# W1's high part times the input's high and low parts in one 512-column matmul, with the halves added on VectorE

**Profiler page.** The page is one execution under the profiler, slowest core; times in us unless marked ns, Lnnn a source line. Parts: engine busy times, 40 slices in busy tenths (PEclk is TensorE's granted clock), DMA queues, the critical chain, the costliest instruction groups (busy, mean ns, idle before and its releaser), DMA issues.

```text
span 164.4 us, 2321 instructions; the slowest of 8 cores (163.5 to 164.4 us)
## 1 busy us (share of the span) xinstructions
PE 155.3 (94%) x824; PEld 126.4 (77%) x824; DVE 92.7 (56%) x266; ACT 71.2 (43%) x154; POOL 42.9 (26%) x73
## 2 busy tenths in 40 slices
PE   2988999999999999999999999999999999999990
PEld 2976436687328998976999998898899899899970
DVE  2878995889577689996496276332131111442053
ACT  3385437887116774560546492432123222222210
POOL 2360854000600865333144330000000094000011
PEclk9999988888888888888888888888888888888888
DMA  7899999999999922970500000000000400021003
GB/s 120 235 305 309 364 327 339 330 296 338 336 327 353 291 60 68 319 191 4 124 0 4 0 0 0 0 0 4 0 0 1 64 4 0 0 92 37 0 0 128
DMA packets 6539, 22.07 MB, mean 134 GB/s; under 512 B 768, under 2 KB 2560, under 8 KB 4736
## 3 DMA queue, kind: packets, MB, share of 16 engines
q1 hardware_dynamic: 6384, 21.80, 43.5%
q10 hardware_dynamic: 144, 0.13, 0.2%
HBM read 20.87 MB, written 1.05 MB: 133 GB/s over the span
## 4 chain that ended last, share of the span: by engine, by line
PE 89%; DMA 4%; DVE 3%; SPq 1%; ACT 1%; issue 1%; ACTq 0%
PE bank L720 11%; PE bank L729 10%; PE bank L721 10%; PE bank L536 10%; PE bank L537 10%; PE bank L538 10%; PE bank L678 5%; PE bank L562 5%; PE bank L552 5%; DMA prefix<-h_prefix 4%; PE bank L606 3%; PE bank L572 1%; PE bank L641 1%; PE bank L685 1%; PE bank L673 1%; PE bank L545 1%
## 5 line engine op out<-in xcount | busy, mean ns | idle before, releaser
L969 DVE TENSOR_TENSOR h_lo<-bank,h_hi 128x256 fp32r<-128x256 f32 (+1 forms) x29 | 12.8, 442 | 51.6 <-ACT h_hi L799 51.6
L720 PE MATMUL bank<-u_hi,w_hi 128*128 128x256 f32 (+1 forms) x120 | 35.2, 320 | 0.3 <-ACT u_hi L805 0.3
L439 POOL TENSOR_TENSOR w_lo<-w_raw,w_hi 128x512 fp32r<-128x512 f32 x16 | 22.5, 1410 | 45.9 <-ACT w_hi L799 35.4
L721 PE MATMUL bank<-u_hi,w_lo 128*128 128x256 f32 (+1 forms) x120 | 34.3, 312 | 0.0
L720 PEld LDWEIGHTS bank<-u_hi,w_hi 128*128 128x128 f32 x120 | 26.3, 219 | 2.5 <-issue 1.0
L721 PEld LDWEIGHTS bank<-u_hi,w_lo 128*128 128x128 f32 x120 | 26.3, 219 | 1.6 <-issue 0.3
L537 PE MATMUL bank<-w_lo,h_hi 128*128 128x512 f32 x62 | 26.9, 434 | 0.0
L536 PE MATMUL bank<-w_hi,h_hi 128*128 128x512 f32 x62 | 26.9, 434 | 0.0
L799 ACT ACTIVATE h_hi<-bank 128x256 fp32r<-128x256 f32 (+1 forms) x29 | 11.6, 400 | 35.3 <-PE bank L538 35.2
L538 PE MATMUL bank<-w_hi,h_lo 128*128 128x512 f32 x62 | 26.8, 432 | 0.0
L933 ACT ACTIVATE bank<-bank,small 128x256 f32<-128x256 f32 (+1 forms) x30 | 13.9, 462 | 26.0 <-PE bank L729 25.2
(11 more groups left out here) (171 smaller groups left out, 194.4 us busy)
## 6 DMA issues: line engine op xcount, KB each, us to landing
mod_w<-h_mod SPq DMA_DIRECT2D x7, 1024.0 KB, 18.5
w_raw<-h_w SPq DMA_DIRECT2D x7, 1024.0 KB, 19.9
prefix<-h_prefix SPq DMA_DIRECT2D x4, 256.0 KB, 4.6
x<-h_x SPq DMA_DIRECT2D x4, 256.0 KB, 10.5
w_raw<-h_w SPq DMA_DIRECT2D x1, 768.0 KB, 21.7
b_raw<-h_b SPq DMA_DIRECT2D x1, 512.0 KB, 9.9
c_nat<-h_c SPq DMA_DIRECT2D x1, 512.0 KB, 16.4
b_raw<-h_mod SPq DMA_DIRECT2D x1, 512.0 KB, 9.1
```

Source lines behind the costliest of these rows:

```text
L439: return nc.gpsimd.tensor_tensor(o, a, b, ALU.subtract)
L720: nc.tensor.matmul(hidden(step), w1_hi[g][:, k, part], u_hi[:, k, tokens(step)], start=(j == 0), stop=False)
L721: nc.tensor.matmul(hidden(step), w1_lo[g][:, k, part], u_hi[:, k, tokens(step)], start=False, stop=False)
L969: return nc.vector.tensor_tensor(o, a, b, op)
```

**Starting point.**

- time, median of 3 runs: 150.16 us
- span of the profiled execution, slowest core: 164.4 us
- the profiled execution's spans over the 8 cores: 163.5 to 164.4 us
- PE busy: 155.3 us (94%), 824 matmuls
- PE weight loads (overlap PE): 126.4 us (77%), 824
- DVE busy: 92.7 us (56%), 266 instructions
- ACT busy: 71.2 us (43%), 154 instructions
- granted TensorE clock, mean of the slowest core: 0.836
- granted clock, 66 us to the end: 0.81

**Computes.**

```python
mod = t @ Wm + bm
shift_a, scale_a, gate_a, shift_ff, scale_ff, gate_ff = jnp.split(mod, 6, axis=-1)
y_mod = _ln(y) * (1 + scale_a[:, None]) + shift_a[:, None]
a_y = _s5(y_mod, Lam_re, Lam_im, B_re, B_im, C_re, C_im, D_diag, log_step)   # a scan over 1024 tokens
y = y + gate_a[:, None] * a_y
scale_c, shift_c = jnp.split(t @ Wc + bc, 2, axis=-1)
y_norm = _ln(y) * (1 + scale_c[:, None]) + shift_c[:, None]
y_mod = y_norm * (1 + scale_ff[:, None]) + shift_ff[:, None]
h = jax.nn.gelu(y_mod @ W1 + b1)        # W1 is 512 x 2048
ff_y = h @ W2 + b2                      # W2 is 2048 x 512
return y + gate_ff[:, None] * ff_y
```

**Change tried.**

`u_hi` and `u_lo` become two slices of one tensor. In the steps of `WIDE` (9 to 13 and 16 to 27) W1's high part is multiplied with both of them in one matmul of 512 columns: the high products go to one half of the bank, the low products to the other, and W1's low part is added to the second half. VectorE then reduces the two halves into a tile in SBUF, on which GELU, the high copy and the low subtraction work.

```diff
+WIDE = (*range(9, ALONE), *range(FT, STEPS - LAG))
...
-        u_hi = sb("u_hi", [P, KD, TOK], F32R)
-        u_lo = sb("u_lo", [P, KD, TOK], F32R)
+        u_parts = sb("u_parts", [P, KD, 2, TOK], F32R)
+        u_hi, u_lo = u_parts[:, :, 0], u_parts[:, :, 1]
+        summed_in = sb("summed_in", [P, LAG, HTOK])
...
+        def summed(step):
+            return summed_in[:, step % LAG]
+
+        def activated(step):
+            return summed(step) if step in WIDE else hidden(step)
...
             def w1_high(step):
...
-                if step >= LAG:
+                if step - LAG in WIDE:
+                    pe.wait_ge(hid_summed, WIDE.index(step - LAG) + 1)
+                elif step >= LAG:
                     pe.wait_ge(h_lo_done, step - LAG + 1)
...
+            def w1_wide(step):
+                first, end, f = SCHEDULE[step]
+                g, part = f // GROUP, tile(f % GROUP)
+                if step - LAG in WIDE:
+                    pe.wait_ge(hid_summed, WIDE.index(step - LAG) + 1)
+                else:
+                    pe.wait_ge(h_lo_done, step - LAG + 1)
+                if step < FT:
+                    pe.wait_ge(w1_split, f + 1)
+                both = bank[step % LAG][:].rearrange("p (a t) -> p a t", a=2)
+                for k in range(KD):
+                    nc.tensor.matmul(both, w1_hi[g][:, k, part], u_parts[:, k, :, tokens(step)], start=(k == 0), stop=False)
+                    last = nc.tensor.matmul(both[:, 1], w1_lo[g][:, k, part], u_hi[:, k, tokens(step)], start=False,
+                                            stop=(k == KD - 1))
+                last.then_inc(hid_done, 1)
+
+            def w1_product(step):
+                if step in WIDE:
+                    w1_wide(step)
+                else:
+                    w1_high(step)
+                    w1_low(step)
...
             for step in range(LAG, STEPS):
                 if step < STEPS - 1:
-                    w1_high(step)
-                    w1_low(step)
+                    w1_product(step)
                 if step == STEPS - 2:
-                    w1_high(step + 1)
-                    w1_low(step + 1)
+                    w1_product(step + 1)
                 w2_products(step - LAG)
...
             for step in range(STEPS):
-                act.wait_ge(hid_done, step + 1)
+                if step in WIDE:
+                    act.wait_ge(hid_summed, WIDE.index(step) + 1)
+                else:
+                    act.wait_ge(hid_done, step + 1)
                 f = SCHEDULE[step][2]
-                nc.scalar.activation(hidden(step), hidden(step), ACT.Gelu_apprx_tanh,
+                nc.scalar.activation(activated(step), activated(step), ACT.Gelu_apprx_tanh,
...
-                copy(h_high(step), hidden(step)).then_inc(h_hi_done, 1)
+                copy(h_high(step), activated(step)).then_inc(h_hi_done, 1)
...
+            def sum_passes(step):
+
+                dve.wait_ge(hid_done, step + 1)
+                dve.wait_ge(h_lo_done, step - LAG + 1)
+                parts = bank[step % LAG][:].rearrange("p (a t) -> p a t", a=2)
+                nc.vector.tensor_reduce(summed(step), parts.rearrange("p a t -> p t a"), mybir.AxisListType.X, ALU.add)\
+                    .then_inc(hid_summed, 1)
+
             for step in range(STEPS):
+                if step in WIDE:
+                    sum_passes(step)
                 dve.wait_ge(h_hi_done, step + 1)
-                low(h_low(step), hidden(step), h_high(step)).then_inc(h_lo_done, 1)
+                low(h_low(step), activated(step), h_high(step)).then_inc(h_lo_done, 1)
```

More of the change, by code:

```diff
@@ L225, in build @@
             sem(n) for n in ("w1_hi_done", "w1_split", "w2_hi_done", "w2_split"))
+        hid_summed = sem("hid_summed")
         hid_done, gelu_done, h_hi_done, h_lo_done, h_used = (
```

**Outcome.** Slower: a run takes 0.91% more time than it did.

The kernel became slower. Its median is 151.54 us (151.34 to 151.72, 4 runs) against 150.31 us of the kernel before (150.08 to 150.57, 4 runs); the ratio is 1.0091, with a 95% interval of 1.0073 to 1.0108, which is 1.4 us (0.0091 x 150.31), between 1.1 and 1.6 us. The profile of the kernel before was taken in an execution with a granted TensorE clock of 0.81 from 66 us on, while the profiles of the changed kernel and of all experiments have 1.00 there, and the runs behind these times and all ratios have means of 0.99 to 1.00. A full-clock profile of the old order of work comes with the first experiment.

A forecast was written before the change was run, and what follows sets the result against it. TensorE was taken to bound the kernel; 0.23 us saved by wider matmuls, with the added reductions of about 0.7 us per step hidden, gave likeliest 149.9 us against 150.31 us before, range 149.0 to 150.8 us.

The forecast's parts named there:

- TensorE sets the time: Where the change acts, TensorE bounds the kernel: the chain is 89% PE, never idle from 84 to 153 us.
- what the form saves: In 17 steps, four pairs of 256-column matmuls become four of 512: 3.4 ns a pair, 0.23 us in all.
- the sums of steps 16 to 27 are hidden: From step 16 on the added 0.7 us reduction is hidden, as the copy behind GELU waited 1.2 us for W2's product.
- It just fits, so nothing of it reaches PE.: Steps 9 to 13: step 14's low parts end near 101.7 instead of 100.3 us, ahead of low products at 101.86.
- both terms: At step 14: the low parts' delay, from 100.3 to 101.7 us, and the room before the low products at 101.86.
- the prediction's sum: Steps 9 to 13, rows added up in order: step 14's low parts end near 101.7 us, its low products begin at 101.86.
- The way to the other side: Unprofiled, PE may reach step 14 earlier, DVE not: about 1 us waiting, 151.0 us; slower by over 0.3% had chance 0.24.

The follow-up runs named there:

- the first experiment: Both of the input's parts in one tensor, but no wide step and no sum, against the kernel before the change: ratio 0.9998 (0.9983 to 1.0012).

**Why the prediction was wrong.**

The main cause of the loss is the five new VectorE reductions in steps 9 to 13. They made VectorE late, and TensorE waited for it in step 14, the first step that needs the second half's input; up to its last W1 product this took 4.83 instead of 2.96 us, a loss of 1.87 us. With these five sums left out (and GELU of these steps back in the bank) and all wide matmuls kept, the kernel took 0.9963 of the time before, and with them 1.0091. The prediction had said 149.9 us, no measurable difference.

- **Right: TensorE sets the time, and the wide form saves no columns.** Outside the waits in step 14 it never waited after 60 us, and a changed step went from 2.82 to 2.78 us at full clock.
- **Mis-sized: what the form saves.** The prediction had 3.4 ns for each pair of 256-column matmuls made one, 0.23 us in all, from a profile at a granted clock of 0.81; the wide form has no profile at that clock. At 1.00 the traces give 0.57 us from step 9 to the end (67.88 us narrow without sums, 67.31 us wide without the early sums), 8.4 ns for each of 68 pairs. With wide steps 16 to 27 alone the kernel took 0.9966 of the time before. The Trainium skill, "TensorE: Matmul & The Clock Gate", section "Wait — 56ns, not 53.3ns?", gives a matmul about 2.5 ns beside its columns at full clock; by that 68 fewer would save an estimated 0.17 us. The measured saving is over three times that, and it decides.
- **Right: the sums of steps 16 to 27 are hidden.** The reduction takes 0.69 us, as estimated, and the copy behind GELU still waited for the W2 product, by 0.21 us.
- **The step that failed: "It just fits, so nothing of it reaches PE."** The prediction put the low parts of step 14's input at 101.7 instead of 100.3 us, just ahead of the products that need them at 101.86 us, and took this fit from the profile at 0.81 over to runs at full clock. At full clock the low parts end at 94.76 us with the sums against 92.20 us in the old order, a delay of 2.56 us and not 1.4 us (against the wide kernel without the early sums it is 2.95 us), and the slack was 0.61 us and not 1.6 us.
- **Why both terms moved with the clock.** With the sums VectorE and ScalarE hand the work to each other in a row (sum, GELU, high copy, low part beside W2's high part, W2's low part), and don't wait for TensorE there. This round takes 2.84 us. At full clock TensorE's step takes 2.79 us, so the lag from the second normalization, until 80.4 us, is carried to step 14. In the profile at 0.81 a step took 3.18 us (125.08 to 128.26 us), and there the lag would have shrunk. An estimate from the traces bears this out: the stretch from step 9's sum to the end of the low parts takes 14.32 us, and laid from 87.45 us in the slower profile, where VectorE was free after the normalization, it ends at 101.77 us, 0.09 us in time. By this estimate the prediction's sum holds for its own profile and fails for the timed runs; no profile of the changed kernel at 0.81 exists to confirm it. In the old order VectorE waits for TensorE's products and speeds up with them (12.82 us at 0.81, 11.50 us at 1.00 for the same stretch), while its instructions are as long at either clock (a 128x512 subtraction 0.69 us in both profiles).
- **A wait that the prediction's sum doesn't have:** the first product of step 14 needs the bank that step 12's sum frees. That sum came at 90.49 us, behind the input's casts in VectorE's queue, and cost 0.68 of the 1.87 us.
- **The way to the other side was the true one.** The prediction named it, as the less likely: at the clock of the timed runs TensorE reaches step 14 earlier, VectorE doesn't, about 1 us of waiting, 151.0 us. It had the right place and cause and 1 us where the traces have 1.87 us. The sum adds up: 1.87 us lost in step 14 less 0.57 us gained by the wide form are 1.30 us, which is what the traces differ by from step 9 to the last matmul (69.18 against 67.88 us), and the timed ratio gives 1.4 us with an interval of 1.1 to 1.6 us.
- **Not the wide matmuls.** With the same sums and halves but twelve matmuls of 256 columns in a step the kernel took 1.0113 of the time before, and step 14 lost 1.68 us; the loss needs no wide matmul. Nor do the sums slow TensorE by reading the bank beside it: from step 9 up to step 14 it took 14.56 us with them and without. The new tensor layout alone took 0.9998.

**What to carry to other kernels.**

Before a small saving on the bounding engine is bought with an instruction on another, look for the stretch in which that other engine is late, and follow its queue to the next point where the bounding engine needs it; an instruction between two handovers also makes work serial that ran side by side, and costs more than its own length. If one round of the helping engines is as long as a step of the bounding engine, a delay isn't made up on the way. Read slack from a profile at the clock of the timed runs, since the bounding engine's pace moves with it, and a chain of other engines that waits for none of its products keeps its own; here the same change in steps 16 to 27 alone gains 0.3%.

**What the runs showed of the hardware.**

- The same work ran at a granted clock of 0.81 in one profile and at 1.00 in another, with spans of 164.4 and 148.2 us; the means over the span are 0.831 to 0.836 on the eight cores of the first and 0.997 to 1.000 on those of the second. Full clock is the 2.4 GHz level; 0.81 lies between the two levels. The Trainium skill, "TensorE: Matmul & The Clock Gate", section "Seeing it yourself", tells of a limiter that holds a die at 13/16 of full clock, 1.95 GHz; 13/16 is 0.8125, and this trace's 0.81 agrees. The page has it set in once three cores of a die run dense matmuls; the profile at 1.00, with the same work on all eight cores, shows that it need not.
- The matmuls didn't scale with the clock. In the narrow form twelve of 256 columns took 133.3 ns each at 0.81 and 119.2 ns at 1.00 (113.16 to 114.59 us), a ratio of 1.12, where the clocks alone would give 1.23. Six of 512 columns took 263.3 and 231.7 ns each (111.77 to 113.16 us). Two of 256 columns thus cost 6.7 ns more than one of 512 at 1.00 (2 x 119.2 - 231.7) and 3.4 ns more at 0.81 (266.7 - 263.3), and fewer and wider ones gained more at full clock than the slower profile told. Where the time beside the columns goes wasn't tried.
